# Prologue of a fused attention and feed-forward layer: order of code loads, one bias group, and the statistics steps

### What is the reference?

```python
xn = layernorm(x)                                   # (8, 2048, 1024)
q, k, v = xn @ Wq + bq, xn @ Wk + bk, xn @ Wv + bv
scores = where(causal, q @ k.T / 32, -1e30)
e = exp(scores - max(scores over both axes))        # one maximum and one sum per batch element
attn = (e / sum(e over both axes)) @ v
h = layernorm(xn) * gamma + beta
y = silu(h @ w1 + b1);   z = y @ w2 + b2            # w = (codes - 128) * scales
out = xn + attn + xn + 0.5 * z
```

### Which lines change?

- Sync queue: the stores of the first four normalized tiles come before the first code loads (`q32`), and the sixth store and one input load before the next pair of code loads.
- The column sum of the query-side bias (`bias_col(0)`) leaves the place before tile 14 of the product and becomes the first group of the attention's list, "K", in the bank of that group. Its eviction `rb_ev` moves with it into ScalarE's timetable.
- The 15 small operations that turn variances into the three normalization rows (`stats`) become single steps. Other work stands between them: weight low halves in the first batch, product low halves in the second, and timetable slots in the third. A step waits for the one before it, no longer right after each operation.
- On VectorE the low halves of the weights (`w_lo`) come earlier than most bias steps and than `dg(3)`, and on TensorE each statistics row of the last chunk comes one weight chunk earlier. The first evictions on ScalarE and VectorE are interleaved otherwise.

```diff
@@ plan and timetable
     if _J == 3:
-        GROUPS += [("R", 2, _r) for _r in range(3)]
+        GROUPS += [("K", 0, 0)] + [("R", 2, _r) for _r in range(3)]
...
-    for i, name in enumerate(("stA", "sqrt", "stB", "sqrt", "stC")):
-        t = at["bn", 15] + 4 + 4 * i
-        if name == "sqrt":
-            act.append((t, "sqrt", 4 + i // 2))
-        else:
-            dve.append((t, name, 2))
+    for s in range(15):
+        t = at["bn", 15] + 4 + 1.6 * s + (5 if s >= 2 else 0) + (5 if s >= 10 else 0)
+        dve.append((t, "st", (2, s)))
+        if s in (0, 9):
+            act.append((t + 1.5, "sqrt", 4 + s // 9))
@@ TensorE
-            if ec >= 5:
-                w.wait_ge(a_row, ec - 5)
-                row(3, ec - 5, PB[7]).then_inc(p_row, 1)
+            if ec >= 4:
+                w.wait_ge(a_row, ec - 4)
+                row(3, ec - 4, PB[7]).then_inc(p_row, 1)
...
-        w.wait_ge(a_row, 2)
-        row(3, 2, PB[7]).then_inc(p_row, 1)
...
             elif t == 14:
-                w.wait_ge(v_ac, 2 * ND)
-                bias_col(0)
-                w.wait_ge(a_rc, 2)
+                w.wait_ge(a_rc, 1)
...
+                elif kind == "K":
+                    w.wait_ge(v_ac, 2 * ND)
+                    for i8 in range(ND):
+                        i = bias_col(0, i8, ps)
+                        if i8 == ND - 1:
+                            i.then_inc(p_a, 1)
+                        yield
@@ ScalarE, after the weights
+            if ec >= 6:
+                rowev(3, ec - 6)
-        for r in range(3):
-            rowev(3, r)
-        for t in range(4):
-            n_hi(t)
+        rowev(3, 2)
+        n_hi(0)
+        n_hi(1)
         xh(0)
+        n_hi(2)
+        n_hi(3)
+        hh(0)
+        xh(1)
         n_hi(4)
-        hh(0)
...
         n_hi(13)
-        bias_ev(0)
+        cq(0, 0)
         sqrt(2)
-        cq(0, 0)
         cq(0, 1)
@@ VectorE
         w_bias(1, 2)
+        w_lo(3)
         bn(2)
         bn(3)
-        stats_a(0)
-        w_lo(3)
+        for s in range(2):
+            stats(0, s)
+        w_lo(4)
+        for s in range(2, 10):
+            stats(0, s)
+        w_lo(5)
+        for s in range(10, 15):
+            stats(0, s)
+        dg(3)
+        w_lo(6)
         w_bias(1, 3)
-        stats_b(0)
-        w_lo(4)
-        stats_c(0)
-        dg(3)
-        w_lo(5)
-        w_bias(1, 4)
-        w_lo(6)
-        w_bias(1, 5)
         w_lo(7)
-        w_bias(1, 6)
-        w_bias(1, 7)
+        for ec in range(4, ND):
+            w_bias(1, ec)
...
+        for s in range(2):
+            stats(1, s)
         n_lo(13)
-        stats_a(1)
-        stats_b(1)
+        for s in range(2, 10):
+            stats(1, s)
         n_lo(14)
-        stats_c(1)
+        for s in range(10, 15):
+            stats(1, s)
         n_lo(15)
         dg(2)
@@ sync queue
-        xnst(0)
-        xnst(1)
+        for p in range(4):
+            xnst(p)
         q32(0, 0)
-        xnst(2)
         q32(0, 1)
-        xnst(3)
-        q32(1, 0)
         xnst(4)
         xnat(6)
+        xnst(5)
+        q32(1, 0)
         q32(1, 1)
-        xnst(5)
         xnat(7)
```

More of the change, by code:

```diff
@@ L89, in group_cost @@
         return [0.1] * 4
+    if kind == "K":
+        return [0.5] * ND
     if kind == "R":
@@ L272, in timetable @@
             act.append((t, "cev", a))
+        elif kind == "K":
+            act.append((t, "rbev", 0))
         elif kind == "R":
@@ L596, in pairs, with bias_col @@
             return PAIRS if ec >= 2 else PAIRS[:1]
[L598 to L603, removed]
+        def bias_col(b, i8, ps):
+            return tensor.matmul(ps[:, i8:i8 + 1], ACQ[b][:, i8 * 128:i8 * 128 + 128], ONES[:, 0:1],
+                                 start=True, stop=True)
         def row(c, r, ps):
@@ L627, in prog_pe @@
                 w.wait_ge(a_row, 3)
-                bias_col(1)
+                for i8 in range(ND):
+                    i = bias_col(1, i8, PB[7])
+                i.then_inc(p_rc, 1)
             elif t == 14:
-                w.wait_ge(v_ac, 2 * ND)
-                bias_col(0)
-                w.wait_ge(a_rc, 2)
+                w.wait_ge(a_rc, 1)
             w.wait_ge(v_n, MFREE[t])
@@ L690, in att_free @@
                 w.wait_ge(a_c, n)
+            elif kind == "K":
+                w.wait_ge(a_rc, 2)
             elif kind == "R":
@@ L835, in rowev, with cb_ev, rb_ev @@
             scalar.activation(ROWS[c][:, r, :], ps[:], AF.Copy).then_inc(a_row, 1)
-        def bias_ev(b):
-            w.wait_ge(p_rc, 2 - b)
-            scalar.activation((RB, CB)[b][:], PB[7][:, 8 * b:8 * b + 8], AF.Copy).then_inc(a_rc, 1)
+        def cb_ev():
+            w.wait_ge(p_rc, 1)
+            scalar.activation(CB[:], PB[7][:, 0:8], AF.Copy).then_inc(a_rc, 1)
+        def rb_ev():
+            w.wait_ge(p_a, GIDX["K", 0, 0] + 1)
+            scalar.activation(RB[:], PB[att_bank(GIDX["K", 0, 0])][:, 0:8], AF.Copy).then_inc(a_rc, 1)
         def xh(p):
@@ L907, in silu @@
             w.wait_ge(g_yl, K)
-            w.wait_ge(p_a, 1)
+            w.wait_ge(p_a, GIDX["C", 3, 0] + 1)
             scalar.activation(YF[:], YP[K % 2][:], AF.Silu).then_inc(a_sf, 1)
@@ L976, in prog_act @@
                 sqrt(ec - 3)
-        for r in range(3):
-            rowev(3, r)
-        for t in range(4):
-            n_hi(t)
+            if ec >= 6:
[3 more added lines that the diff above has]
+        n_hi(1)
         xh(0)
+        n_hi(2)
+        n_hi(3)
+        hh(0)
+        xh(1)
         n_hi(4)
-        hh(0)
         n_hi(5)
-        xh(1)
+        hh(1)
         n_hi(6)
-        hh(1)
-        bias_ev(1)
+        cb_ev()
         for p in range(2, ND):
@@ L1025, in prog_act @@
                 cev(i)
+            elif name == "rbev":
+                rb_ev()
             elif name == "bhi":
@@ L1046, in prog_dve @@
         w = Waits(vector)
[L1047 to L1053, removed]
+        done = {"f2": 0, "oz": 0}
         def setup():
@@ L1071, in bn @@
             vector.bn_aggr(MV[:, t, :], BNS[u % 2][:]).then_inc(v_bn, 1)
[L1073 to L1079, removed]
-            cols = STATS[i]
-            if i == 1:
-                w.wait_ge(a_as, 20)
-            else:
-                w.wait_ge(v_bn, (n_bn(3), 0, n_bn(15))[i])
-            small_op(vector.tensor_scalar(VE[:, cols], MV[:, cols, 1], EPS, None, ALU.add))
@@ L1087, in stats_b @@
[L1087 to L1101, removed]
+        def newton(r, ve, na, s):
+            if s == 0:
+                return vector.tensor_tensor(na, r, r, ALU.mult)
+            if s == 1:
+                return vector.tensor_tensor(na, na, ve, ALU.mult)
+            if s == 2:
+                return vector.tensor_scalar(na, na, -0.5, 1.5, ALU.mult, ALU.add)
+            return vector.tensor_tensor(r, r, na, ALU.mult)
@@ new lines, in stats @@
+        def stats(i, s):
+            cols = STATS[i]
+            mean, var, ve, sq, na = MV[:, cols, 0], MV[:, cols, 1], VE[:, cols], SQ[:, cols], NA[:, cols]
+            r1, r2 = MR[:, 1, cols], MR[:, 2, cols]
+            w.wait_ge(v_st, 15 * i + s)
+            if s == 0:
+                if i == 1:
+                    w.wait_ge(a_as, 20)
+                else:
+                    w.wait_ge(v_bn, (n_bn(3), 0, n_bn(15))[i])
+                ins = vector.tensor_scalar(ve, var, EPS, None, ALU.add)
+            elif s == 1:
+                ins = vector.tensor_copy(MR[:, 0, cols], mean)
+            elif s == 2:
+                w.wait_ge(a_sq, 2 * i + 1)
+                ins = vector.reciprocal(r1, sq)
+            elif s < 7:
+                ins = newton(r1, ve, na, s - 3)
+            elif s == 7:
+                ins = vector.tensor_tensor(na, r1, r1, ALU.mult)
+            elif s == 8:
+                ins = vector.tensor_tensor(na, na, var, ALU.mult)
+            elif s == 9:
+                ins = vector.tensor_scalar(ve, na, EPS, None, ALU.add)
+            elif s == 10:
+                w.wait_ge(a_sq, 2 * i + 2)
+                ins = vector.reciprocal(r2, sq)
+            else:
+                ins = newton(r2, ve, na, s - 11)
+            ins.then_inc(v_st, 1)
@@ L1110, in dg @@
                 w.wait_ge(a_cq[1], NF)
+            w.wait_ge(v_st, 15 * (1 if c == 3 else 2 if c == 2 else 3))
             for r in range(3):
@@ L1295, in prog_dve @@
         w_bias(1, 2)
+        w_lo(3)
         bn(2)
         bn(3)
-        stats_a(0)
-        w_lo(3)
-        w_bias(1, 3)
-        stats_b(0)
-        w_lo(4)
-        stats_c(0)
-        dg(3)
-        w_lo(5)
-        w_bias(1, 4)
-        w_lo(6)
-        w_bias(1, 5)
-        w_lo(7)
-        w_bias(1, 6)
-        w_bias(1, 7)
[L1312 to L1316, removed]
+        for s in range(2):
[8 more added lines that the diff above has]
+        w_lo(6)
+        w_bias(1, 3)
+        w_lo(7)
+        for ec in range(4, ND):
+            w_bias(1, ec)
+        xu(0)
+        xn(0)
+        n_lo(0)
+        n_lo(1)
+        xu(1)
```

(5 more changed lines are left out.)

### What does the profiler show before the change?

How to read it: one execution, slowest core, us unless ns; L and a number is a source line. 1 busy time by engine, 2 the same in 40 slices (tenths; PEclk the granted TensorE clock), 3 DMA queues, 4 the chain that set the end, 5 groups by cost and what they waited for, 6 DMA issues and landing times.

```text
span 1752.7 us, 31695 instructions; the slowest of 8 cores (1746.0 to 1752.7 us)
## 1 busy us (share of the span) xinstructions
PE 1692.9 (97%) x7996; PEld 785.1 (45%) x7996; DVE 1296.1 (74%) x1813; ACT 918.6 (52%) x1431; POOL 1036.4 (59%) x849
## 2 busy tenths in 40 slices
PE   7959989999999999999999999999999999999998
PEld 3424435444444444445444444444444444444443
DVE  5756998887776998667776776776766877776675
ACT  3445666666654555444444578787445333333333
POOL 0443667777645697445556577777666545555556
PEclk9979999999999999999999999999999999999999
DMA  9135855556435442123224534343214643523222
GB/s 299 47 96 174 229 147 166 165 169 191 146 127 164 129 145 97 49 73 105 87 73 139 163 112 134 105 132 103 76 49 137 198 124 120 160 79 97 70 76 97
DMA packets 111821, 221.13 MB, mean 126 GB/s; under 512 B 14112, under 2 KB 21280, under 8 KB 111648
## 3 DMA queue, kind: packets, MB, share of 16 engines
q1 hardware_dynamic: 111648, 219.11, 40.5%
HBM read 155.10 MB, written 63.96 MB: 125 GB/s over the span
## 4 chain that ended last, share of the span: by engine, by line
PE 86%; DVE 4%; DMA 4%; issue 2%; ACT 1%; POOL 1%; SPq 1%; DVEq 0%; POOLq 0%; ACTq 0%
PE PB L678 12%; PE PB L680 12%; PE PB L669 12%; PE PB L670 12%; PE PB L778 10%; PE PB L741 9%; PE PB L759 9%; PE PB L728 8%; PE PB L592 1%; DMA Q<-hq 1%; DMA XT<-xT 1%; DMA WS<-wqk 1%; DVE YP L1202 1%; PE PB L609 1%; DVE ACQ L1135 1%
## 5 line engine op out<-in xcount | busy, mean ns | idle before, releaser
L1422 POOL TENSOR_TENSOR ACC<-ACC,TMP 128x512 f32<-128x512 f32 x512 | 658.6, 1288 | 506.4 <-ACT TMP L900 487.2
L1202 DVE SCALAR_TENSOR_TENSOR YP<-PB,CST,YP 128x512 f32<-128x512 f32 x896 | 670.0, 748 | 204.2 <-PE PB L670 164.2
L900 ACT ACTIVATE TMP<-PB,CST 128x512 f32<-128x512 f32 x496 | 339.7, 685 | 630.4 <-PE PB L680 627.5
L1217 DVE SCALAR_TENSOR_TENSOR ACC<-PB,CST,ACC 128x512 f32<-128x512 f32 x512 | 382.5, 747 | 168.5 <-PE PB L680 149.5
L669 PE MATMUL PB<-H,Q 128*128 128x512 bf16 x1024 | 388.5, 379 | 12.2 <-DVE ACC L1217 5.6
L678 PE MATMUL PB<-Y,Q 128*128 128x512 bf16 x1024 | 388.3, 379 | 3.1 <-DVE YP L1202 1.9
L680 PE MATMUL PB<-Y,Q 128*128 128x512 bf16 x1024 | 388.3, 379 | 1.2 <-POOL Y L1408 1.2
L670 PE MATMUL PB<-H,Q 128*128 128x512 bf16 x1024 | 388.6, 379 | 0.0
L778 PE MATMUL PB<-PP,VT 128*128 128x512 bf16 (+2 forms) x960 | 263.6, 347 | 0.0
L741 PE MATMUL PB<-XC,BT 128*128 128x512 bf16 (+3 forms) x960 | 260.5, 347 | 0.2 <-DVE BT L1224 0.2
L759 PE MATMUL PB<-WV,XC 128*128 128x512 bf16 x768 | 247.3, 379 | 0.0
(11 more groups left out here) (107 smaller groups left out, 1315.3 us busy)
## 6 DMA issues: line engine op xcount, KB each, us to landing
Q<-hq SPq DMA_DIRECT2D x192, 256.0 KB, 2.9
QST<-q SPq DMA_DIRECT2D x64, 512.0 KB, 5.7
hq<-Q SPq DMA_DIRECT2D x64, 256.0 KB, 2.8
XNAT<-x SPq DMA_DIRECT2D x16, 512.0 KB, 8.9
hS<-SOUT SPq DMA_DIRECT2D x28, 256.0 KB, 2.6
SIN<-hS SPq DMA_DIRECT2D x28, 256.0 KB, 3.0
hP<-PST SPq DMA_DIRECT2D x28, 256.0 KB, 2.6
PP<-hP SPq DMA_DIRECT2D x28, 256.0 KB, 4.8
```

The lines of the kernel that those rows point to most:

```text
L900: scalar.activation(TMP[u % 4][:], PB[ffn_bank(n)][:], AF.Identity, scale=sc).then_inc(a_f2, 1)
L1202: vector.scalar_tensor_tensor(YP[K % 2][:], PB[ffn_bank(n)][:], S1[:, k * 8 + g:k * 8 + g + 1], YP[K % 2][:], ALU.mult, ALU.add).then_inc( ...
L1217: vector.scalar_tensor_tensor(ACC[:, g, :], PB[ffn_bank(n)][:], sc, ACC[:, g, :], ALU.mult, ALU.add).then_inc(v_f2, 1)
L1422: gpsimd.tensor_tensor(ACC[:, g, :], ACC[:, g, :], TMP[u % 4][:], ALU.add).then_inc(g_acc, 1)
```

### How fast was the old version?

| what | value |
|---|---|
| time, median of 3 runs | 1757.14 us (1754.76 to 1758.41) |
| profiled execution: time | 1754.43 us |
| profiled execution: span of the slowest core | 1752.7 us (cores 1746.0 to 1752.7) |
| TensorE busy | 1692.9 us, 97% of the span |
| VectorE busy | 1296.1 us, 74% |
| ScalarE busy | 918.6 us, 52% |
| GpSimd busy | 1036.4 us, 59% |
| HBM traffic | 125 GB/s over the span |

### What happened to the run time?

Faster: a run takes 1.4% less time than it did.

The ratio of the times, after to before, is 0.9861, with a 95% interval of 0.9838 to 0.9884: the kernel became faster by 24.4 us (1757.3 x 0.0139; 20.4 to 28.5). Three executions of the changed kernel took 1729.45, 1733.64 and 1734.48 us. In two more (1901.77 and 1927.40 us) the cores of one die ran at a lower clock, as in some executions of most kernels here; ratios and times leave such executions out, and where a profile caught one, its rows and medians are those of the other die. The profiled execution took 1733.64 us; its slowest core had a span of 1731.8 us.

A forecast was written before the change was run, and what follows sets the result against it. TensorE, 97% busy, was taken as the bound, improvable only in idle or low clock before 300 us. Gains 18.1 + 4.6 + 5.3 + 3 - 2 = 29, taken as 28, gave 1729 us, range 1719 to 1743.

The forecast's parts named there:

- the 18.1 us wait: TensorE's query-side bias matmul, before the product's last two tiles, waits for VectorE's eighth bias step; moving it was to gain 18.1 us.
- the code conversion: First code conversion on ScalarE also needs the eighth bias step; the 18.1 us wait might merely move there, part of the 1765 us case.
- about 14 us leaving the chain: VectorE's bias chain was to lose 10.8 us of store waits and 3.0 us waiting for ScalarE, with stores ahead of code loads.
- The clock: TensorE from 120 to 140 us: 17.58 us of matmul ran at 0.74 after the idle; about 4.6 us more gain.
- The early stretch: First statistics row, one weight chunk earlier on TensorE: new wait of 5.2 us, some 3 us coming back, net loss 2 us.
- some 3 us coming back: Offset to the first statistics row's new wait: a low half arrives sooner and the first evictions start sooner.
- The restarts: A few restarts were expected to remain, so the summed gain of 29 us was taken as 28; no place named.
- The third batch of statistics: Later statistics near 230 us: single steps were to take most of a 5.3 us wait and 3 us of low clock.
- the 5.3 us wait: TensorE's wait for VectorE's accumulation near 230 us; splitting the later statistics into single steps should remove most of it.
- the shift reaches the end: After 300 us TensorE hardly idles, so the early gain should carry through to the kernel's end.

### Why was the prediction right?

It forecast 1729 us, 28 us faster, with a range of 1719 to 1743 us; the kernel became 24.4 us faster, to about 1733 us. The main cause is the one it named, and it needs both of its halves: the query-side bias sum left the place before tile 14, and the stores left the queue places behind the code loads, which shortened VectorE's chain. The kernel before with these two parts alone is 20.6 us faster; the changed kernel with both put back is 5.4 us faster; with the bias sum alone put back, so that it keeps the new queue order, 13.5; with the sync queue's old order alone put back, so that it keeps the bias sum's new place, 10.4.

- **That the 18.1 us wait goes only if VectorE's chain gets shorter too**: right, and measured. With the sync queue's old order put back VectorE waited 13.2 us for stores, and TensorE waited 12.9 us for that chain at tile 15, through the bank of tile 12. The prediction had named another carrier of the same wait, the code conversion; the bank came first. It had about 14 us leaving the chain, 10.8 for stores and 3.0 for ScalarE behind an input tile. The eighth bias step ended 12.6 us earlier (121.6 to 109.0, median of the cores). The stores' part went; the wait for ScalarE is 4.6 us after, since the last input load still stands behind the second pair of code loads in the queue.
- **The clock**: the prediction added 4.6 us for matmuls at 0.74. Of the kernel before, the windows from 112 to 120 and from 120 to 130 us show 0.50, which is 1.2 GHz, behind an idle that began near 104 us, and 0.97 from 130 to 140 (rows below). The Trainium skill, page "TensorE: Matmul & The Clock Gate", section "What's actually happening", says that "the default state is throttled, and activity releases the throttle"; the trace agrees, with 0.50 after the idle and 0.97 once tiles 14 and 15 run. By the terms of the prediction (18.1 + 4.6 - 2 = 20.7 us) the product should end 20.7 us earlier. It ended 25.0 us earlier, of which 4.0 is the bias sum itself (122.0 us to the start of tile 14 at 126.0), which had only been moved: 21.0 us of true gain. That it fits so closely is partly luck: the early stretch lost less than priced, and the wait of 0 to 2.1 us before tile 15, on the eight cores, was not priced.

```profile
112.00:120.00 8.00, 0.00 (x0) 0.00 (x0) 6.15 (x6) 7.34 (x17) 4.65 (x4) 0.50 0.24 86
120.00:130.00 10.00, 7.58 (x22) 5.02 (x23) 4.40 (x13) 3.54 (x7) 2.68 (x2) 0.50 0.00 0
130.00:140.00 10.00, 10.00 (x43) 4.47 (x42) 1.43 (x6) 1.84 (x4) 0.00 (x0) 0.97 0.00 0
```

- **The early stretch, priced at a loss of 2 us**: nearly neutral. The prediction set 5.2 us for a new wait of the first statistics row against some 3 us coming back, and no row stood behind the 3. The row waits 4.5 us for VectorE on the slowest core; the waits for low halves, 5.2 us, became 1.8 us for high halves; and tile 7 starts at 60.5 us (median of the cores) where it started at 60.1.
- **The restarts, priced at 1 us**: this is the term that was mis-sized. The prediction took 1 us off for "a few restarts" and did not name the first slots, where the loss was. From the first layer-one matmul to the first column sum the kernel takes 15.3 us where it took 7.6. Of these 7.7 us 4.0 pay for the moved bias sum by its old cost, at a clock of 0.50, and the other 3.7 were lost. With the bias sum behind the three statistics rows in place of ahead of them, the stretch took 10.8 us, the last row of the next chunk started 4.1 us earlier, and the kernel was 30.0 us faster than before in place of 24.4, with intervals that overlap. Ahead of the rows, the sum delays them. VectorE, which works in order, stood 6.8 us before its next normalization until the rows were there (2.5 us with the sum behind them), and TensorE then waited 2.6 us for VectorE to free a bank (0.6 us with the sum behind them). The clock took the rest: from 120 to 126 us TensorE was busy throughout at 0.50. It had fallen before the 2.6 us wait, so that wait is not its cause; what set it off is not shown.
- **The third batch of statistics, priced at 8.3 us for the single steps**: the size fits, the cause mostly doesn't, and that is luck. The stretch became 7.3 us shorter, and the 5.3 us wait went. But with the batch in blocks again, and the rest of the change kept, that wait was only 2.8 us, the stretch only 2.7 us longer, and the time did not change beyond its interval; the single steps also bring 3.9 us of short waits, of which the blocks leave 1.1. With the single steps but with the queue order and the bias sum of before, the stretch was 6.6 us shorter than before (134.7 us), so the two remedies overlap: either one gives most of the 7.3 us. One run does not fit this: with the bias sum alone put back, single steps and all, the stretch took 138.0 us, only 3.3 us less than before, with a 3.4 us wait of TensorE for VectorE's evictions on the slowest core. Whether the other remedy works by the bias group's shift of the attention against VectorE's timetable, or by data that comes earlier, was not tried and stays open.
- **That the shift reaches the end**: right. From the last statistics row of the second chunk to the end the median core takes 1462.9 us before and 1463.3 after.

### What carries over to other kernels?

When a wait is taken off a busy engine, ask what the next instructions of that engine need: here tile 15 and the code conversion hung on the same late chain, and freeing tile 14 without shortening the chain was worth 5.0 us of the 19.0 that both gave. A queue that issues transfers in order is part of such a chain: a store that frees a buffer should not stand behind a load that waits for later work. And work that is moved out of a stall goes somewhere: three places further down the list it cost 4.1 us less by the start of the last row, and 5.6 us less by the measured gains, whose intervals overlap.

### What did the runs show of the hardware?

- Matmuls can look busy and be slow: from 120 to 126 us of the changed kernel's slowest core TensorE counts 6.00 us of busy time in 6.00 at a granted clock of 0.50. From 120 to 130 us its layer-one matmuls take 526 to 570 ns each on average, and 378 ns in the same window at a clock of 1.00, with the bias sum behind the rows. The busy time, 9.31 and 9.44 us of 10, doesn't tell the two apart; the clock and the mean duration do.
- The cores of one execution differ by about as much as the effects looked for here: spans from 1718.8 to 1731.8 us after the change, 1746.0 to 1752.7 before. After the change the first layer-one matmul already starts anywhere from 111.8 to 116.2 us, and the last row of the next chunk from 259.8 to 265.9; on the slowest core tile 15 waited 2.1 us for its bank, behind an input tile that ScalarE had waited for. Where the rest of the spread comes from was not looked into.
